# Second batch in units of 128, 256 and 128 tokens, halves of squares on GpSimd, and new orders on all queues

## The chip, the cores and the metric

One core of a Trainium2 chip runs the whole kernel. The metric is the device time of one execution in microseconds, median of several. The core has five engines with their own in-order instruction queues: TensorE (PE), VectorE (DVE), ScalarE (ACT), GpSimd (POOL) and SyncE (SP, which here issues almost all DMAs). They wait for each other through semaphores. In the traces PEld is the weight load of TensorE.

## The reference

The input is x, 2 x 512 x 256 in fp32. Three stages follow each other, each with a residual:

```
x = x + 0.5 * ffn(layernorm(x))      # int8-quantised 256x256 matmul
x = x + attn(layernorm(x))           # gated linear attention + gated MLP
x = x + 0.5 * ffn(layernorm(x))

def ffn(x):    x_q = round(x / x_scale)   # x_scale = max|x| per token / 127
               return (x_q @ w_q.T) * x_scale * w_scale + bias
def attn(x):   xn = rmsnorm(x) * ln1_w
               q, k, v, g = xn@Wq, xn@Wk*s, xn@Wv, xn@Wg+bg
               gk = log_sigmoid(xn@Wkg1@Wkg2 + bkg2) / 16
               S = S*exp(gk) + k v^T ; o = q S      # scan over the 512 tokens, 16 heads
               o = silu(g) * headnorm(o) ; x = x + o@Wo
               xn2 = rmsnorm(x) * ln2_w
               return x + (silu(xn2@W1) * (xn2@W3)) @ W2     # hidden 704
```

## The kernel before

The 1024 tokens are eight tiles of 128. They are grouped in six units, numbered 0 to 5, that hold 1, 1, 2 (first batch) and 2, 1, 1 tiles (second batch); a unit of one tile is called narrow here, one of two tiles wide. Every unit goes through the same stages, and each engine has a list of stages (`STAGES`), written out by hand as text, that it works through in exactly this order. A stage name is followed by its unit, and where needed by the pass (1 for the first quantised layer, 2 for the last) or by a part. So `xnT 1 3` is the transpose of unit 3's normed tokens for the attention, `sum 1 1` the second partial sum of unit 1.

The life of a unit: `bns`/`bna` (mean and variance on DVE, L1094, L1100), `cen` (ACT L696 or DVE L1116), `amax`, `rec`, `inv` (DVE), `round` (ACT L703 or DVE), `xqT` (PE transposes L904, then a copy on ACT L710 or DVE L1123), `ffn` (PE L926), `scale` and `ffn` on DVE (L1173, L1188). Then the norms of the attention: `nvar` (DVE), `nrs` (a -0.5 power, on ACT as Ln and Exp L716/L718 or on POOL), `norm1` (ACT L723, which needs `nt` and `nm` of POOL, or DVE L1194), `xnT` (PE L914, copy ACT L733). Then the projections `kz`, `v`, `q`, `g` (PE L856), the copy `v` of ACT (L780), and `load` on SP: eight DMAs per unit that spread v over the partitions (L499). POOL multiplies with the keys (`kv`, L608), DVE scans (`scan`, L1234 narrow, L1239 wide) and multiplies with the queries (`qs`, L1261); PE adds up (`sum`, L976). A narrow unit that is not the first of its batch also needs the small DVE operations `decayed` (L1207) and `carry` (L1215), two each, which bring in the state of the unit before it. Every narrow unit needs `reset` (L1201).

Then `osq` (ACT L800, squares), `var` (PE L991, head means of squares, two matmuls that add the two halves), `rln`/`rstd` (ACT), `og` and `on` (DVE), `wo` (PE L1002), `res` (DVE L1286), `sq` (ACT L822), `mrs` (ACT or POOL), `norm2` (ACT L835), `xnT 2`, `upa`/`upb` (PE L856), `silu` (ACT), `hid` (DVE L1312 and after), `down` (PE L1036), `x2` (DVE L1323), and the last quantised layer, which ends with `ffn 2` on DVE and the store. `skip` and `x2b` are plain additions that stand on POOL or DVE.

On PE every stage but `sum`, `q`, `down` takes the next of four PSUM banks in turn, and waits until the former content has been read. `warm` stages are matmuls whose result nobody reads.

The code already has a branch that was not used: with a `half u` stage on POOL, the two halves of the squares are added there and `var u` is one matmul.

```
halved = squares_halved(u)
if halved:
    pe.wait_ge(half_ready, sum(squares_halved(w) for w in range(u)) + 1)
...
parts = 1 if halved else 2
```

## Time and profile before

| | |
|---|---|
| runs | 143.63, 143.70, 145.34 us, median 143.7 |
| the profiled execution | 144.86 us, its span 143.1 us |
| PE | 124.9 us busy, 829 matmuls |
| PEld | 101.9 us |
| DVE | 117.8 us |
| ACT | 92.6 us |
| POOL | 83.1 us |
| granted TensorE clock | mean 0.971 |
| HBM | 4.68 MB read, 1.05 MB written |

The span runs from the first to the last instruction; the rest of the execution's time lies around it. Every fp32 matmul of the code is two MATMUL records in the trace. Busy times of PE are unions of records whose ends are modelled, so a busy PE need not be at its peak; the distance between the starts of matmuls says how fast it really goes.

### The profile page before, as it was taken

Reading aid. Unit: us, or ns where it says so; the run is one execution under the profiler, and the core shown is the slowest. Engines: PE = TensorE matmul, PEld = TensorE weight load, DVE = VectorE, ACT = ScalarE, POOL = GpSimd, SP = SyncE. Lnnn points to the kernel's source line nnn. Section 1 sums busy time; section 2 is a strip of 40 time slices with the busy share of each in tenths; the row PEclk is TensorE's granted clock in tenths of the full one; section 3 lists DMA queues with packets and bytes.
Section 4 is the critical chain, followed back from the end, with each engine's and each line's share of the span. In section 5 each row is a group of like instructions: output and inputs, shape, how many; then the busy total and the mean of one; then the engine's idle time right before and its main releaser. Section 6 shows DMA issues by size and latency. Waiting matters only on the chain. (4 is left out here: it accounts for less than half of the span.)

```text
span 143.1 us, 2909 instructions
## 1 busy us (share of the span) xinstructions
PE 124.9 (87%) x829; PEld 101.9 (71%) x829; DVE 117.8 (82%) x291; ACT 92.6 (65%) x229; POOL 83.1 (58%) x164
## 2 busy tenths in 40 slices
PE   0088779998999999999999999999999999999640
PEld 0043566995796779669999668779868879899420
DVE  1989669997999799999899999989974366674893
ACT  4599959979999940977459714967486162415650
POOL 4498977979951999949796302770300430646150
PEclk9999968999999999999999999999999999999985
DMA  4969406777989997018300740000000000000034
GB/s 113 296 154 297 155 5 145 172 175 178 189 226 260 266 249 207 2 25 199 74 0 9 178 113 0 2 7 0 0 0 0 0 5 0 0 9 28 5 112 147
DMA packets 14032, 14.31 MB, mean 100 GB/s; under 512 B 2928, under 2 KB 11456, under 8 KB 14016
## 3 DMA queue, kind: packets, MB, share of 16 engines
q1 hardware_dynamic: 13600, 13.73, 37.2%
q10 hardware_dynamic: 416, 0.39, 0.8%
q8 instruction: 7, 0.11, 0.3%
q14 instruction: 9, 0.07, 0.2%
HBM read 4.68 MB, written 1.05 MB: 40 GB/s over the span
## 5 line engine op out<-in xcount | busy, mean ns | idle before, releaser
L608 POOL TENSOR_TENSOR kv<-kv,k_sb 128x256 f32<-128x256 f32 (+1 forms) x48 | 42.3, 910 | 9.1 <-DMA kv<-v_sb 9.1
L856 PE MATMUL bank<-xT,w 128*128 128x128 f32 (+1 forms) x240 | 38.2, 311 | 0.2 <-DVE og L1279 0.2
L856 PEld LDWEIGHTS bank<-xT,w 128*128 128x128 f32 x240 | 34.0, 191 | 3.4 <-issue 0.8
L1239 DVE TENSOR_TENSOR_SCAN kv<-bank,kv 128x256 f32<-128x256 f32 x32 | 20.7, 700 | 1.0 <-POOL kv L608 1.0
L1234 DVE TENSOR_TENSOR_SCAN kv<-bank,kv 128x256 f32<-128x256 f32 x32 | 21.3, 715 | 0.0
L1036 PE MATMUL bank<-w,hid 128*128 128x256 f32 x80 | 20.0, 385 | 0.1
L1261 DVE TENSOR_TENSOR qs<-kv,bank 128x1024 f32<-128x1024 f32 x16 | 19.2, 1212 | 0.4 <-PE bank L976 0.2
L660 ACT ACT_TABLE_LOAD x15 | 19.2, 1283 | 0.3
L1036 PEld LDWEIGHTS bank<-w,hid 128*128 128x128 f32 x80 | 14.2, 190 | 3.2 <-issue 0.8
L845 ACT ACTIVATE sil<-bank 128x256 f32<-128x256 f32 (+1 forms) x12 | 5.3, 450 | 11.4 <-PE bank L856 11.4
L1312 DVE TENSOR_TENSOR hid<-sil,bank 128x256 f32<-128x256 f32 (+1 forms) x12 | 6.0, 503 | 5.5 <-ACT sil L845 2.7
L1173 DVE SCALAR_TENSOR_TENSOR bank<-bank,xs,half_ws 128x256 f32<-128x256 f32 x16 | 7.3, 485 | 3.2 <-PE bank L926 2.0
L856 PE MATMUL bank<-xT,wv 128*128 128x128 f32 (+1 forms) x48 | 9.1, 338 | 0.8 <-DVE x L1188 0.8
L634 POOL TENSOR_TENSOR x<-x,xin 128x256 f32<-128x256 f32 (+1 forms) x4 | 3.4, 866 | 10.5 <-DVE xin L1286 10.5
L976 PE MATMUL bank<-qs,pick 128*32 128x256 f32 x128 | 8.8, 386 | 0.3 <-DVE qs L1261 0.3
L856 PEld LDWEIGHTS bank<-xT,wv 128*128 128x128 f32 x48 | 7.7, 212 | 1.6 <-POOL wv L540 0.9
L733 ACT ACTIVATE xT<-bank,lnw 128x128 f32<-128x128 f32 (+1 forms) x22 | 7.6, 415 | 1.5 <-PE bank L914 1.5
L926 PE MATMUL bank<-wqT,xqT 128*128 128x256 bf16 x32 | 6.2, 317 | 2.6 <-ACT xqT L710 2.0
L600 POOL TENSOR_TENSOR rl<-lg,rl 128x128 f32<-128x128 f32 (+1 forms) x6 | 3.3, 550 | 9.0 <-ACT lg L762 7.0
L554 POOL TENSOR_SCALAR var<-mv 128x1 f32<-128x1 f32 (+1 forms) x12 | 2.5, 205 | 10.4 <-DVE mv L1100 9.7
L703 ACT ACTIVATE cen<-cen,rounder,inv 128x256 f32<-128x256 f32 x15 | 8.2, 592 | 0.1
L1002 PE MATMUL bank<-wo,og 128*128 128x256 f32 x32 | 8.1, 385 | 0.0
(128 smaller groups left out, 252.6 us busy)
## 6 DMA issues: line engine op xcount, KB each, us to landing
kv<-v_sb SPq DMA_DIRECT2D x32, 128.0 KB, 2.4
kv<-v_sb SPq DMA_DIRECT2D x16, 256.0 KB, 6.9
w<-L_attn_W SPq DMA_DIRECT2D x3, 640.0 KB, 6.6
x_in<-L_attn_x SPq DMA_DIRECT2D x4, 128.0 KB, 4.0
x_in<-L_attn_x SPq DMA_DIRECT2D x2, 256.0 KB, 4.7
out<-x_in SPq DMA_DIRECT2D x4, 128.0 KB, 1.7
out<-x_in SPq DMA_DIRECT2D x2, 256.0 KB, 2.2
w_in<-L_ffn_weight ACTq DMA_DIRECT2D x1, 256.0 KB, 3.5
```

What stands on the lines that cost most here:

```text
L608: pool.tensor_tensor(slot, slot, keys, ALU.mult).then_inc(kv_ready, 1)
L660: act.preload_act_table_set(TABLES[s[1]])
L703: ins = act.activation(cen[:, i, :], cen[:, i, :], ACT.Identity, scale=inv[:, st - 1, i:i + 1], bias=rounder[:, 0:1])
L733: ins = act.activation(xT[:, k, tokens(u)], pb[:, k * T:k * T + T], ACT.Copy, scale=lnw[:, st - 1, k:k + 1])
L856: mm = pe.matmul(dst, weights[k], xT[:, k, tokens(u)], start=(k == 0), stop=(k == KC - 1))
L976: mm = pe.matmul(bank[O_BANK][32 * i:32 * i + 32, columns], pick[:, par, :], qs[:, n % 2, i * 2 * P:i * 2 * P + 2 * P], start=(par == 0), ...
L1002: mm = pe.matmul(pb[:, i * D:i * D + D], og[:, u % 2, t * T + i * P:t * T + i * P + P], wo[:, t, :], start=(t == 0), stop=(t == 1))
L1036: mm = pe.matmul(pb[:, i * D:i * D + D], src[:, i * P:i * P + P], w2[:, c, :], start=(c == 0 and i == 0), stop=done)
L1173: ins = dve.scalar_tensor_tensor(out=pb[:, i * D:i * D + D], in0=pb[:, i * D:i * D + D], scalar=xs[:, st - 1, tile:tile + 1], in1=half_ws[ ...
L1234: dve.tensor_tensor_scan(slots, bank[u % 2][:, 0:2 * T], slots, firsts[0], ALU.mult, ALU.add).then_inc(scanned, 1)
L1239: dve.tensor_tensor_scan(slot, bank[u % 2][:, 0:T], slot, firsts[t], ALU.mult, ALU.add).then_inc(scanned, 1)
L1261: dve.tensor_tensor(dst, src, factor, ALU.mult).then_inc(qs_ready, 1)
```

## The change

The units of the second batch hold 1, 2, 1 tiles instead of 2, 1, 1. So unit 3 is narrow, unit 4 wide, and only unit 5 and unit 1 need `decayed` and `carry`. Four `half` stages (units 2 to 5) are added on POOL. The scale `xs` is one instruction per tile with two operands from memory, instead of a product `xm` and then a second instruction; `rho` likewise (`rt` is gone); `nt` and `nm` are not used any more, since all of `norm1` moves to DVE (before: units 1 to 4 on ACT). `nrs` of units 0 to 3 moves from ACT to POOL, `mrs 1` from ACT to POOL, `skip 3` and `skip 4` from DVE to POOL, `x2b 1` and `x2b 3` from POOL to DVE and `x2b 4` the other way, `xqT 2 2` to ACT. In the last layer DVE does `cen` of units 1, 2, 5 (before 1, 4), `round` of 2, 3 (before 4) and the copy `xnT 2` of 4, 5 (before 4). All five lists have a new order. On SP, `wv` and `wo` come right behind x, `w3` and `w1` follow, and `w2` (before: at the start) comes behind `load 2 6`.

```
-UNITS = [(0, 0, 1), (0, 1, 1), (0, 2, 2), (1, 0, 2), (1, 2, 1), (1, 3, 1)]
+UNITS = [(0, 0, 1), (0, 1, 1), (0, 2, 2), (1, 0, 1), (1, 1, 2), (1, 3, 1)]
...
     "sync": stages(
-        "x 0, x 1, x 2, x 3, x 4, x 5, small, wload wk, wload wv, wload wg, wload w1, wload wq, wload w2, load 0 "
+        "x 0, x 1, x 2, x 3, x 5, x 4, wload wv, wload wo, small, wload w3, wload w1, wload wq, wload wk, wload "
...
-                elif s[0] == "xm":
+                elif s[0] == "xs":
                     _, st, u = s
                     pool.wait_ge(pool_step, made["xp", st, u])
                     pool.wait_ge(amax_ready[st], u + 1)
-                    mark(pool.tensor_tensor(xs[:, st - 1, tiles(u)], amax[:, st - 1, tiles(u)],
-                                            var[:, st - 1, tiles(u)], ALU.mult), s)
-                elif s[0] == "xs":
-                    _, st, u = s
-                    pool.wait_ge(pool_step, made["xm", st, u])
-                    pool.tensor_scalar(xs[:, st - 1, tiles(u)], xs[:, st - 1, tiles(u)], 1.0 / QMAX, 1e-12, ALU.mult, ALU.max
-                                       ).then_inc(xs_ready[st], 1)
+                    for i in range(*tiles_of(u)):
+                        ins = pool.tensor_scalar(xs[:, st - 1, i:i + 1], amax[:, st - 1, i:i + 1],
+                                                 var[:, st - 1, i:i + 1], QMAX * 1e-12, ALU.mult, ALU.max)
+                    ins.then_inc(xs_ready[st], 1)
...
-                elif s[0] == "rt":
+                elif s[0] == "rho":
                     u = s[1]
                     pool.wait_ge(nrs_ready[u], 1)
-                    mark(pool.tensor_tensor(rho[:, tiles(u)], nvar[:, 1, tiles(u)], nrs[:, 1, tiles(u)], ALU.mult), s)
...
+                    for i in range(*tiles_of(u)):
+                        ins = pool.tensor_scalar(rho[:, i:i + 1], nvar[:, 1, i:i + 1], nrs[:, 1, i:i + 1],
+                                                 nrs[:, 0, i:i + 1], ALU.mult, ALU.mult)
+                    ins.then_inc(rho_ready, 1)
...
-                    act.activation(half_ws[:, :], pb[:, 0:D], ACT.Copy, scale=0.5).then_inc(ws_ready, 1)
+                    act.activation(half_ws[:, :], pb[:, 0:D], ACT.Copy, scale=0.5 / QMAX).then_inc(ws_ready, 1)
```

**First place: PE from the projections of unit 1 to the first sum.** Before, the first sum (`qs,pick`) comes directly behind `g` of unit 2, and the transposes `ident,cen` of units 3 and 4 (x6) stand behind it:

```order
L856 MATMUL bank<-xT,wv 128x256 x4
L856 MATMUL bank<-xT,wg 128x128 x4
L856 MATMUL bank<-xT,wg 128x256 x4
L976 MATMUL bank<-qs,pick 32x256 x8
L914 MATMUL bank<-ident,cen 128x128 x6
L856 MATMUL bank<-xT,wq 128x256 x2
```

In the changed kernel the rows in the same place are these:

```order
L847 MATMUL bank<-xT,wv 128x256 x4
L905 MATMUL bank<-ident,cen 128x128 x2
L847 MATMUL bank<-xT,wg 128x256 x4
L847 MATMUL bank<-xT,gw 128x256 x2
L847 MATMUL bank<-xT,wk 128x256 x2
L905 MATMUL bank<-ident,cen 128x128 x4
L967 MATMUL bank<-qs,pick 32x256 x8
L847 MATMUL bank<-xT,wg 128x128 x4
```

The transposes of units 3 and 4 (2 and 4) now stand ahead of the first sum.

**Second place: DVE around its first scan.** Before, the first scan (`kv<-bank,kv`) follows statistics alone, and the row with x7 is the rest of unit 0's scans:

```order
L1094 BN_STATS stats<-x 128x6 x2
L1201 MEMSET bank 128x1
L1100 BN_AGGR mv<-stats 128x2 x4
L1234 SCALAR_TENSOR_TENSOR kv<-bank,kv 128x256
L1108 TENSOR_SCALAR nvar<-mv 128x2
L1109 TENSOR_SCALAR nvar<-mv 128x2
L1108 TENSOR_SCALAR nvar<-mv 128x1
L1109 TENSOR_SCALAR nvar<-mv 128x1
L1234 SCALAR_TENSOR_TENSOR kv<-bank,kv 128x256 x7
```

In the changed kernel the norms (`cen<-x,mv,nrs`, L1185) stand before and between the scans:

```order
L1185 TENSOR_SCALAR cen<-x,mv,nrs 128x256 x2
L1085 BN_STATS stats<-x 128x6 x2
L1164 SCALAR_TENSOR_TENSOR bank<-bank,xs,half_ws 128x256
L1192 MEMSET bank 128x1
L1091 BN_AGGR mv<-stats 128x2 x2
L1185 TENSOR_SCALAR cen<-x,mv,nrs 128x256
L1225 SCALAR_TENSOR_TENSOR kv<-bank,kv 128x256
L1179 TENSOR_TENSOR x<-x,bank 128x256
L1099 TENSOR_SCALAR nvar<-mv 128x2
L1100 TENSOR_SCALAR nvar<-mv 128x2
L1225 SCALAR_TENSOR_TENSOR kv<-bank,kv 128x256 x3
L1192 MEMSET bank 128x1
```

DVE now carries the norms of units 1 to 4, and part of unit 5's statistics comes later.

**Third place: POOL ahead of the first halving.** Before, between the key products of unit 3 (`kv<-kv,k_sb`, 128x512 for a wide unit) POOL has this:

```order
L608 TENSOR_TENSOR kv<-kv,k_sb 128x512 x3
L593 TENSOR_TENSOR rho<-rho,nrs 128x2
L600 TENSOR_TENSOR rl<-lg,rl 128x256
L600 TENSOR_TENSOR rl<-lg,rl 128x128
L608 TENSOR_TENSOR kv<-kv,k_sb 128x512
L634 TENSOR_TENSOR x<-x,xin 128x256
```

And in the changed kernel (unit 3 is narrow, `mrs` is `mrs 1`, and `osq<-osq 128x256` is `half 2`):

```order
L599 TENSOR_TENSOR kv<-kv,k_sb 128x256 x4
L610 TENSOR_SCALAR mrs<-ssum 128x1
L612 TENSOR_TENSOR mrs<-mrs,half_exp 128x1
L583 TENSOR_SCALAR rho<-nvar,nrs 128x1 x2
L599 TENSOR_TENSOR kv<-kv,k_sb 128x256 x3
L625 TENSOR_TENSOR x<-x,xin 128x256
L599 TENSOR_TENSOR kv<-kv,k_sb 128x256
L591 TENSOR_TENSOR rl<-lg,rl 128x256
L604 TENSOR_TENSOR osq<-osq 128x256
```

The halving waits behind a `mrs` that ACT did before, the last four key products of unit 3 and `skip 1`.

## Rows read from the trace of the kernel before

**Rows 1.** The page: the span in 40 slices, busy tenths.
```profile
PE   0088779998999999999999999999999999999640
DVE  1989669997999799999899999989974366674893
```

**Rows 2.** Busy time by stretch: us, then busy us (x instructions) of each engine.
```profile
core 0: us, PE busy (x) PEld busy (x) DVE busy (x) ACT busy (x) POOL busy (x), PEclk, DMA share, GB/s
44.00:60.00 16.00, 15.19 (x122) 12.60 (x114) 14.96 (x26) 10.74 (x28) 14.14 (x15) 1.00 0.79 203
60.00:80.00 20.00, 19.93 (x154) 17.05 (x148) 19.26 (x37) 14.61 (x38) 14.65 (x21) 1.00 0.28 67
100.00:120.00 20.00, 19.86 (x117) 16.70 (x116) 11.94 (x26) 10.62 (x25) 4.27 (x10) 1.00 0.00 1
```

**Rows 3.** Timeline of PE: start us, us, instructions merged, idle before.
```profile
99.75 5.35 PE L856 MATMUL bank<-xT,w 128*128 128x256 f32 x24
...
125.72 4.63 PE L856 MATMUL bank<-xT,w 128*128 128x128 f32 x40
```

**Rows 4.** Busy time by stretch around the first projections, as rows 2.
```profile
14.00:16.00 2.00, 1.54 (x12) 0.88 (x10) 1.05 (x4) 2.00 (x6) 1.84 (x6) 1.00 0.80 260
...
18.00:19.00 1.00, 0.26 (x1) 0.29 (x2) 1.00 (x3) 1.00 (x5) 1.00 (x4) 0.91 0.02 8
...
20.00:21.00 1.00, 1.00 (x7) 0.81 (x6) 0.18 (x2) 0.26 (x1) 0.53 (x4) 0.50 0.00 0
21.00:22.00 1.00, 1.00 (x8) 0.75 (x6) 0.40 (x1) 0.93 (x6) 0.37 (x2) 0.50 0.00 0
```

**Rows 5.** Timeline of all engines, from unit 0's v to the first scan.
```profile
18.74 1.54 PE L856 MATMUL bank<-xT,wv 128*128 128x128 f32 x6 [0.79 <-DVE x L1188]
...
20.74 0.38 ACT L780 ACTIVATE v_sb<-bank 128x256 f32<-128x256 f32 x1 [1.69 <-PE bank L856]
...
26.24 0.67 DVE L1234 TENSOR_TENSOR_SCAN kv<-bank,kv 128x256 f32<-128x256 f32 x1
```

**Rows 6.** Timeline of PE, the transposes behind the first two sums.
```profile
35.73 0.63 PE L914 MATMUL bank<-ident,cen 128*128 128x128 f32 x4 [0.40 <-ACT gs L791]
```

**Rows 7.** Timeline of PE and DVE around unit 1's second sum.
```profile
43.80 1.07 PE L976 MATMUL bank<-qs,pick 128*32 128x256 f32 x16
...
42.06 1.22 DVE L1261 TENSOR_TENSOR qs<-kv,bank 128x1024 f32<-128x1024 f32 x1
...
47.25 2.67 DVE L1239 TENSOR_TENSOR_SCAN kv<-bank,kv 128x256 f32<-128x256 f32 x4 [1.00 <-POOL kv L608]
```

**Rows 8.** Single operations: x count, ns min/median/max; or busy us, mean ns.
```profile
L1194 DVE TENSOR_SCALAR cen<-x,mv,nrs x2: 407/409/411, 14.2 to 61.8; 128x256 f32<-128x256 f32 x2
...
L1207 DVE TENSOR_TENSOR bank<-kv,bank x6: 151/168/168, 32.9 to 93.0; 128x4 f32<-128x4 f32 x6
...
L600 POOL TENSOR_TENSOR rl<-lg,rl 128x128 f32<-128x128 f32 x4 | 1.8, 459 | 9.0 <-ACT lg L762 7.0 <-ACT rl L751 2.1
...
L600 POOL TENSOR_TENSOR rl<-lg,rl 128x256 f32<-128x256 f32 x2 | 1.5, 732 | 0.0
```

**Rows 9.** Timeline of ACT, PE and POOL from 58 to 63 us.
```profile
58.76 0.42 ACT L822 ACTIVATE squares<-xin 128x256 bf16<-128x256 f32 x1
...
59.70 0.64 PE L976 MATMUL bank<-qs,pick 128*32 128x256 f32 x8 [0.28 <-DVE qs L1261]
...
62.61 0.46 POOL L600 TENSOR_TENSOR rl<-lg,rl 128x128 f32<-128x128 f32 x1 [2.06 <-ACT rl L751]
```

**Rows 10.** Timeline of DVE, the end of the kernel.
```profile
133.42 0.42 DVE L1323 TENSOR_TENSOR x<-x,bank 128x256 f32<-128x256 f32 x1 [0.19 <-PE bank L1036]
133.76 0.42 DVE L1123 CAST xqT<-bank 128x512 bf16<-128x512 int16 x1
...
137.42 0.88 DVE L1173 SCALAR_TENSOR_TENSOR bank<-bank,xs,half_ws 128x256 f32<-128x256 f32 x2
...
140.48 0.42 DVE L1188 TENSOR_TENSOR x_in<-xin,bank 128x256 f32<-128x256 f32 x1
```

20 lines of the change are left out of this document (6 added, 14 removed), and 119 rows, old and new, of the table STAGES.

## The prediction

> **What bounds the kernel now.** First the page, in 40 slices [rows 1]: PE is at 9 tenths from the eighth slice (25 us) to the 37th, DVE at 9 tenths up to about slice 27 and then much less. So there are three stretches: a start in which no engine is full, a middle in which PE and DVE are both full, and a last third in which only PE is. The busy time by stretch says it in numbers [rows 2]: from 60 to 80 us PE is busy 19.93 us of 20 and DVE 19.26; from 100 to 120 us PE 19.86 and DVE 11.94.
>
> A busy PE may still run slowly, so the next view is the distance between its matmuls [rows 3]. Twenty-four records with 256 columns take 5.35 us; the last one is 0.39 us long, so the starts are (5.35 - 0.39) / 23 = 0.215 us apart; forty records with 128 columns take 4.63 us, less the last one's 0.28 and over 39, 0.11 us. A wide record costs about two narrow ones, so PE loses nothing by narrow units, and where it is full, the time that passes is its records times these distances.
>
> So the end is: the point at which PE is fed without pause, plus its work from there, plus its pauses, plus the tail from its last `down 5 2` (end 133.4 us) to the end of the span (143.1), 9.7 us.
>
> **The start.** PE computes `v 0` at 18.74 to 20.7 us, ACT sits idle 1.69 us for it, and DVE's first scan is at 26.24 [rows 5]. In that time the granted clock is 0.50 (the 1.2 GHz level) from 20 to 22 us, after PE had been only 0.26 us busy from 18 to 19; DVE is idle 0.95 us from 14 to 16, 0.82 from 20 to 21 and 0.60 from 21 to 22 [rows 4], 2.4 us in all. In the changed kernel `wv` arrives first of the weights, `vsum` and `wvc` stand early, and `v 0` stands ahead of `kz 0`; the second `warm` stage stands ahead of it too. Working through the new ACT list with the old durations I get the copy of `v 0` at about 19.5 instead of 20.7 us, and DVE no longer waits there. But DVE now does the norms of units 1 to 4, six tiles of 0.41 us [rows 8] that overlap by 0.08 (as the first two rows of [rows 10] do), 2.0 us. So DVE's lead over before is 2.4 - 2.0 = 0.4 us. Bounds: 0, if the norms do not overlap (2.4 - 6 x 0.41), and 1.2 us, by which v comes earlier. I take 0.4, since the idle time is measured and the norms' spacing nearly so. What leaves ACT here (norms, four `nrs` pairs) frees no more than this, as the scans wait for DVE.
>
> **To the second sum of unit 1.** Before, PE gets there late, and pauses on the way: behind the first sums stand the transposes of units 3 and 4, which wait for ACT until 35.73 [rows 6]; the two sums of unit 1 start together at 43.80, so the second at 44.3, while DVE had its `qs` ready at 43.28 [rows 7]. In the new order the transposes are ahead of the first sum, so this pause of 1.1 us goes, and I expect PE to arrive early and wait for DVE: at 43.28 - 0.4 = 42.9, 1.4 us before the old time. But it has done less by then: `kz 3` and `v 3` are narrow now, 16 records of 0.11 instead of 0.215 us, 1.7 us less; `g 3` and `g 4` together are the same. So PE has 1.7 us more to do behind this mark. From here the balance is -1.4 + 1.7 = +0.3 us.
>
> **Work of PE behind the mark.** All four halved `var` stages are behind it. `var` of a wide unit loses two records of 0.215, of a narrow one two of 0.11: 2 x 0.43 + 2 x 0.22 = 1.3 us less. `xqT 2 1` and `ffn 2 1` now stand ahead of `down 5 2` instead of behind it, four short records, 0.3 us more. -1.0 us.
>
> **The halvings on POOL.** Not in the trace of before. The nearest rows are the same addition of two halves in `gl`: 0.46 us for 128x128 and 0.73 for 128x256 [rows 8]. The sum takes 2 x 0.73 + 2 x 0.46 = 2.4 us of POOL, which is busy 14.65 of 20 us where they begin and 4.27 of 20 later [rows 2]. It is put between `osq` and `var`; behind `var` wait `rln`, `rstd`, `on`, `wo`. PE has `down 0 2` and `q 4` between the last sum of unit 2 and `var 2`, 4 + 4 records, 1.7 us, against 0.6 (the square of a wide unit, estimated from its 128x512 form) + 0.73 us plus hand-overs: covered by a hair. `var 3`, `var 4` and `var 5` have 2 to 4 us of cover. I cost it at nothing; the upper bound is 4 x 0.7 = 2.8 us, POOL late by one addition each time, the lower one nothing, as the work saved on PE is counted above. The Trainium skill (GPSIMD Engine Reference, 4.1 Engine selection) says to keep elementwise additions of two inputs on VectorE, as GpSimd is about twice as slow; that speaks against this move. By it the addition belongs on DVE; that the two narrow additions here take 0.46 us on POOL and a narrow product takes 0.41 on DVE is all that the rows can say to it.
>
> **Pauses of PE behind the mark.** DVE idles 1.0 us for POOL's `kv` before 47.25 [rows 7], where the loads of `wo` and `w3` (0.9 MB) had been put between `load 2 2` and `load 2 4`. They are at the start now, and `w2` comes only behind `load 2 6`. This gives DVE 1.0 us more lead; the two pairs of `decayed` and `carry` that go give 4 x 0.16 = 0.6 [rows 8], `hid 3 0` and the wide `x2 2` ahead of the last `qs` take 1.1. PE waits for DVE in this stretch at 59.7 [rows 9]; between 44 and 60 us it is not busy for 0.8 us [rows 2], and by the starts of its records, which leave out the modelled ends, its pauses from 44 us on come to about 2 us. I take 0.5 us off, near the one wait that names DVE (0.28 and the gaps at the sums beside it); bounds 2 off, all of them, and 1.5 more, the extra DVE work and POOL late. So `down 5 2` ends at 133.4 + 0.3 - 1.0 - 0.5 = 132.2 us.
>
> **The tail.** Before, `x2 5` ends at 133.84 and DVE is then full until 140.90 [rows 10], 7.06 us, and 2.2 us for the store follow. In the new list the copy `xqT 2 2` is gone (0.34), so are `scale` and `ffn` of unit 1, which stand before it now (0.45 + 0.33, by the distances in this stretch), and `cen 2 5` is added (0.35). 0.8 us less; bounds 0.3 (DVE waits for ACT's rounding of unit 5 instead) and 1.1.
>
> **The sum.** 143.1 + 0.3 - 1.0 - 0.5 - 0.8 = 141.1 us of span, 2.0 us less. The profiled execution (144.86) lies 1.2 us over the median of 143.7, the fastest runs just under it; I take the difference from the median: 141.7 us. About 2% (2.9 us, so 140.8) is what a measurement can tell from no change; the forecast is inside that.
>
> **The rivals.**
> *More comes through.* If PE's pauses behind the mark (2 us) go altogether and the earlier v gives the full 1.2 us, the result is 141.7 - 1.5 - 0.8 - 0.3 (tail) = 139.1 us. For it: six changes each take something off a queue that was full. Against it: DVE is nearly full up to 100 us and gets 2 us of norms. Chance 0.23; of the forecast's own range a small part lies below 140.8 too.
> *Nothing comes through.* The halving becomes the wait. POOL's `half 2` stands behind `mrs 1`, which waits for ACT's squares of unit 1, and behind four key products and `skip 1`. If each of the four `var` stages waits 0.5 us, the 2.0 us are gone: 143.7, up to 144.5. For it: POOL already waits 2.06 us for ACT at 62 us [rows 9]. Against it: for most units PE has other work ahead. Another way to the same end: the 2.4 us of halvings and the 2.0 us of `skip 3` and `skip 4` run on POOL beside a full DVE; if DVE's instructions stretched by half of that, 2.2 us, the gain would be gone too. The Trainium skill (GPSIMD Engine Reference, 8. Key points) states that the two engines share their SBUF interfaces, with contention where a DVE instruction has two SBUF inputs. Chance of the two together 0.18, of which 0.03 for the stretching.
> *Slower.* One mechanism: POOL's line. `mrs 1` now stands ahead of the last four key products of unit 3; before, those squares were ready at 59.3 us (the row at 58.76 of [rows 9] and 0.19 us for the sum). DVE needs the first of these products only after about 64 us, so there are 3.6 us of slack (the squares plus 0.2 + 0.75 us of POOL); each us by which ACT is later than that is a us of the scan chain and, since PE is fed by it, of the end. To be 2.9 us slower than before ACT would have to be 8.5 us late. Chance 0.05.
>
> **How the numbers follow.** Forecast 0.54 (its own range 140.4 to 143.0), more 0.23 (138.6 to 140.4), nothing 0.18 (143.0 to 145), slower 0.05. Under 140.8: 0.23 and 0.08 of the forecast, 0.31. Over 146.6: 0.05. The rest 0.64. The range 139.3 to 144.0 leaves a tenth on each side.
>
> **What would show it.** After: `v 0` copied by ACT near 19.5 us; PE without a pause between the first sums and the transposes of unit 3; a DVE scan of unit 2 without the 1.0 us wait; `var` x2 records for units 2 to 5 with no idle time before them; `down 5 2` at 132.2 us; 8.9 us from there to the end. Wrong would be: PE idle before `osq,headmean` rows behind POOL; PE idle before `qs,pick` rows by more than 2 us in all; the first scan of DVE later than 26.2 us; or a tail in which DVE waits for ACT.

## The result, and the profile after

The changed kernel takes 146.26 us (median of 20 runs, 144.75 to 148.14) beside 144.26 us of the kernel before (20 runs, 143.39 to 145.56): 1.0117 times as long, 95% interval 1.0090 to 1.0144. In a second measurement it was 145.89 beside 144.74 us, 1.0059 (1.0022 to 1.0096). The ratios are taken over the executions in the chip's faster state alone, so they differ a little from the quotients of the medians. So the change is slower by about 1%, where 1.4% faster was forecast, and the time lies above the forecast's range.

The execution profiled with the first measurement was the fastest of its 20. The rows here are those of the second measurement's profile (span 144.4 us, the same kernel; "after" below), which lies nearer the middle. The two differ in one thing: every mark from `v 0` on is 1.5 us later in the second.

The page of after, in 40 slices, beside [rows 1]:

```profile
PE   0067988999998989799999999999999999999810
...
DVE  2878799999999999999999999999959715178991
...
POOL 4299998989993997945529999081214371009640
PEclk9999999999999999999999999999999999999985
```

DVE is now at 9 tenths from the sixth slice (18 us) to the 29th without a break, where before it had slices at 6 and 7 until the 14th; PE is at 8, 8 and 7 in slices 13, 15 and 17 (43 to 61 us), where DVE is full. The start of the kernel has become DVE's.

Timeline of PE (start us, us, instructions merged, idle time before and what ended it), first in the start, then at unit 1's second sum and in unit 2:

```profile
9.33 1.17 PE L871 MATMUL bank<-wdiag,ones 128*128 128x256 f32 x2
11.87 0.59 PE L877 MATMUL bank<-ident,kg 128*16 128x128 f32 x2 [1.38 <-DMA kg<-L_attn_Wkg]
12.26 1.06 PE L917 MATMUL bank<-wqT,xqT 128*128 128x256 bf16 x4
...
45.31 0.64 PE L967 MATMUL bank<-qs,pick 128*32 128x256 f32 x8 [0.67 <-DVE qs L1252]
...
52.43 0.68 PE L847 MATMUL bank<-xT,w 128*128 128x128 f32 x4 [0.52 <-DVE hid L1303]
...
59.78 0.64 PE L967 MATMUL bank<-qs,pick 128*32 128x256 f32 x8 [0.37 <-DVE qs L1252]
60.82 0.64 PE L967 MATMUL bank<-qs,pick 128*32 128x256 f32 x8 [0.40 <-DVE qs L1252]
```

The first row with a wait is new: the gate's first factor `kg`, a small constant, is loaded behind `wv` and `wo` now, and `ffn 1 0` stands behind its transposes. At 45.31 PE arrives early and waits for DVE's product, as the prediction had it, but at 45.3 us and not at 42.9. The last two answer to [rows 9]: PE waits for DVE's products ahead of two sums of unit 2, not one.

DVE around the first scans, which answers to the scan in [rows 5] and to the norm in [rows 8]:

```profile
25.65 0.74 DVE L1185 TENSOR_SCALAR cen<-x,mv,nrs 128x256 f32<-128x256 f32 x1
26.34 0.69 DVE L1225 TENSOR_TENSOR_SCAN kv<-bank,kv 128x256 f32<-128x256 f32 x1
26.94 0.40 DVE L1179 TENSOR_TENSOR x<-x,bank 128x256 f32<-128x256 f32 x1
27.25 0.76 DVE L1099 TENSOR_SCALAR nvar<-mv 128x2 f32<-128x2 f32 x1
...
28.00 1.84 DVE L1225 TENSOR_TENSOR_SCAN kv<-bank,kv 128x256 f32<-128x256 f32 x3
29.77 0.84 DVE L1185 TENSOR_SCALAR cen<-x,mv,nrs 128x256 f32<-128x256 f32 x1
29.84 0.06 DVE L1192 MEMSET bank<- 128x1 f32 x1
30.52 0.82 DVE L1185 TENSOR_SCALAR cen<-x,mv,nrs 128x256 f32<-128x256 f32 x1
```

The norm (L1185) takes 0.74, 0.84 and 0.82 us where it took 0.41 before, and an addition over 2 values a partition (L1099) takes 0.76 us. They stand ahead of and between the scans, so the scan chain waits for them. POOL at the same time:

```profile
25.52 1.46 POOL L599 TENSOR_TENSOR kv<-kv,k_sb 128x256 f32<-128x256 f32 x2 [0.69 <-ACT k_sb L776]
26.97 0.33 POOL L583 TENSOR_SCALAR rho<-nvar,nrs 128x1 f32<-128x1 f32 x1
27.26 1.42 POOL L599 TENSOR_TENSOR kv<-kv,k_sb 128x256 f32<-128x256 f32 x2
28.63 0.46 POOL L591 TENSOR_TENSOR rl<-lg,rl 128x128 f32<-128x128 f32 x1
29.04 2.15 POOL L599 TENSOR_TENSOR kv<-kv,k_sb 128x256 f32<-128x256 f32 x3
```

Read the ends: the small addition begins at 27.25 and ends at 28.01, and the first of the two products that begin at 27.26 ends at 27.98 (0.73 us each); the last norm ends at 31.34, the last of the three products from 29.04 at 31.19.

Two other things stand in the same part of the trace. Beside POOL's small powers (`nrs`, `var`; one to four values a partition, 0.55 to 1.06 us each) a norm is not stretched: the one at 22.87 takes 0.40 us while such a power runs. And POOL now has three of these powers (`nrs` 1 to 3, 21.59 to 23.94 us, before the change on ACT) ahead of `gl 0` and of its first product, which begins 3.5 us after the end of the copy `v 0`; before it was 2.5 us.

**Where the time went.** Every profile of this study can be cut at the same six marks: the end of ACT's copy of `v 0`; of DVE's `qs 1 1`; of `qs 2 3`; of `x2 5`; of `ffn 2 5`; the end of the span. Lengths between them, in us, each from one profiled execution:

| kernel | to `v 0` | to `qs 1 1` | to `qs 2 3` | to `x2 5` | to `ffn 2 5` | last store | span |
|---|---|---|---|---|---|---|---|
| before | 21.1 | 22.2 | 18.6 | 71.9 | 7.1 | 2.2 | 143.1 |
| after | 22.0 | 23.2 | 17.8 | 72.2 | 6.4 | 2.8 | 144.4 |
| after minus before | +0.9 | +1.1 | -0.9 | +0.3 | -0.7 | +0.6 | +1.4 |
| small_first | 21.4 | 24.6 | 17.8 | 72.2 | 6.4 | 2.4 | 144.8 |
| start_fixed | 22.1 | 24.0 | 17.8 | 72.2 | 6.4 | 2.8 | 145.3 |
| norms_clear | 20.7 | 23.8 | 17.8 | 72.2 | 6.4 | 2.6 | 143.5 |
| no_halves | 21.1 | 23.2 | 17.8 | 72.9 | 6.4 | 2.7 | 144.1 |
| small_late | 21.4 | 21.7 | 18.1 | 71.9 | 7.1 | 2.2 | 142.4 |
| norm_dve | 21.0 | 23.4 | 18.0 | 71.9 | 7.1 | 2.2 | 143.4 |
| halves_three | 21.7 | 21.5 | 18.4 | 71.5 | 7.1 | 2.4 | 142.5 |
| fused_alone | 20.3 | 21.8 | 18.8 | 72.7 | 7.1 | 2.2 | 142.8 |

The five kernels with the changed order agree to 0.1 us in the third and fifth column, and to 0.1 in the fourth while they keep the halvings. What scatters is the first column: 20.2 to 22.3 us over all profiles, in either order (mean 21.0 of eleven with the old start, 21.4 of eight with the new). So of the +0.9 of the first column only about 0.4 shows in the means, which is within their scatter. The one kernel that was profiled twice, the changed one, differs by 1.5 us in this column and by 0.03 us at most in every other.

The +1.1 of the second column is a balance. From the end of the copy `v 0` to the first scan it is 0.8 us less (4.3 against 5.1). From the end of the first scan to the end of `qs 0 0` it is 2.4 us more (8.1 against 5.7). From there to `qs 1 1` it is 0.6 us less (10.1 against 10.7). The 2.4 us are two norms (1.5 us with their stretching, 0.65 without), the last addition of the first layer (0.3), `bns 1 5` (0.3), and 0.3 more for the small additions: about half is plain work that moved behind the first scan, about half is stretching.

### The profile page after: what moved, and what is told of

Its sections match the earlier page's. It is cut to its first block and busy times, and to the rows that moved or that the text cites. A ratio compares the mean times of both kernels' runs of the same rounds, so it can differ in the third digit from the quotient of the medians.

```text
span 143.0 us, 2858 instructions
## 1 busy us (share of the span) xinstructions
PE 123.5 (86%) x821; PEld 100.3 (70%) x821; DVE 122.8 (86%) x297; ACT 87.4 (61%) x208; POOL 89.9 (63%) x155
## 5 line engine op out<-in xcount | busy, mean ns | idle before, releaser
L1027 PE MATMUL bank<-w,hid 128*128 128x256 f32 x80 | 19.4, 384 | 0.0
L694 ACT ACTIVATE cen<-cen,rounder,inv 128x256 f32<-128x256 f32 x13 | 7.1, 592 | 7.0 <-DVE inv L1146 7.0
L813 ACT ACTIVATE squares<-xin 128x256 bf16<-128x256 f32 x8 | 3.3, 410 | 9.3 <-DVE xin L1277 9.3
L604 POOL TENSOR_TENSOR osq<-osq 128x256 f32<-128x256 f32 (+1 forms) x4 | 2.4, 590 | 10.5 <-ACT osq L791 10.5
L847 PE MATMUL bank<-xT,wg 128*128 128x128 f32 (+1 forms) x48 | 8.2, 316 | 0.4 <-ACT gs L782 0.3
L847 PE MATMUL bank<-xT,wv 128*128 128x128 f32 (+1 forms) x48 | 8.1, 311 | 0.0
L847 PEld LDWEIGHTS bank<-xT,wg 128*128 128x128 f32 x48 | 6.7, 191 | 1.5 <-issue 1.2
L557 POOL TENSOR_TENSOR var<-var,half_exp 128x1 f32<-128x1 f32 (+1 forms) x12 | 7.5, 628 | 0.2
```

The source lines that it names most:

```text
L557: mark(pool.tensor_tensor(var[:, st - 1, tiles(u)], var[:, st - 1, tiles(u)], half_exp[:, 0, 0:count(u)], ALU.pow), s)
L694: ins = act.activation(cen[:, i, :], cen[:, i, :], ACT.Identity, scale=inv[:, st - 1, i:i + 1], bias=rounder[:, 0:1])
L847: mm = pe.matmul(dst, weights[k], xT[:, k, tokens(u)], start=(k == 0), stop=(k == KC - 1))
L1027: mm = pe.matmul(pb[:, i * D:i * D + D], src[:, i * P:i * P + P], w2[:, c, :], start=(c == 0 and i == 0), stop=done)
```

## The experiments

**The changed kernel again** (nothing edited).

> The changed kernel once more, nothing edited, for a typical profile of it: the one shown with the result was the fastest of its 20 runs. Theory 1 (the early part: DVE carries the norms of units 1 to 4 as tensor_scalar from SBUF to SBUF beside a busy POOL, each stretched from 0.41 to as much as 0.84 us, so the scans and with them the first sums come late): ratio 1.012 to the kernel before; in a typical profile DVE's excess over the least durations of its forms stands again at 9 to 10 us against 6.7 before, and the first sums of unit 1 end no earlier than before (44.9). Theory 2 (the later part: the units of one, two and one tiles, the halvings, or the tail with the wide store late): same ratio, but the marks until 45 us agree with before, and the time goes after them. Theory 3 (no single place: transfers land later in some executions because the queue of SP is laid out anew): the profile shows the waits for DMA longer than in the fastest one, and the marks differ from it by over 1 us.

Measured: 1.0059 (1.0022 to 1.0096). The table gives +2.0 us in the first two stretches, -0.6 in the next two together, 0.0 in the last two. Theory 1 had the place, the scans and products of units 0 and 1; `v 0` is late too, as theory 3 says. Theory 2 is wrong: what comes after 45 us is on balance shorter, by 0.7 us.

**Early part of the one, later part of the other.** `early_old` and `late_old` join the sequences at 43.6 us on every queue.

> The changed kernel, but on every queue the sequence of the kernel before as far as it had come after 43.6 us (the end of unit 1's scans; norms of units 1 to 4 on ACT, weights in the old order), and the new sequence for the rest, with its units, halvings and tail; the added constant operations on POOL stay fused. Theory 1: the early loss is gone and the later gains (halving, tail 0.7) stay: 0.985 to 0.992 of before, 142.1 to 143.1 us. Theory 2: 1.01 to 1.015, as the changed kernel. Theory 3 (weights' order in the early queue): as theory 1, 0.985 to 0.992, so this run does not tell 1 and 3 apart.

> The mirror of the last: the new sequences as far as they had come after 43.6 us, and from there the order of the kernel before with its units 1, 1, 2, 2, 1, 1, without halvings and with its tail; the additions on POOL are fused. Theory 1: the early loss without the later gains: 1.015 to 1.025, 146.4 to 147.9 us. Theory 2: 0.995 to 1.003. Theory 3: as theory 1.

Measured: `early_old` 1.0086 (1.0055 to 1.0118), `late_old` 1.0048 (1.0016 to 1.0081). Both values lie between the ranges of the two theories, and both intervals reach into that of theory 2, so by the totals alone theory 2 is not excluded; the stretches decide. In the profiles `early_old` gains 0.9 us to `qs 1 1` against after's stretch (22.4) but takes 20.5 us for the next, against 17.8: at the seam `res 0` stands between scans, DVE waits 0.95 and 0.26 us for ACT, and the norm of unit 5 takes 1.30 us beside a wide product of POOL. `late_old` has 23.9 us to `qs 1 1`, and then 17.1, 71.9, 7.1 and 2.2. So the stretch to `qs 1 1` follows the early order; the totals carry the seam and say little. That `late_old` needs 17.1 us for unit 2 in the old units also says that the shorter third column does not come from the new units alone.

**The norms, both ways.** In the changed kernel back to ACT, and in the kernel before to DVE:

```
norm_act (changed kernel)
 vector: - norm1 1, norm1 2, norm1 3, norm1 4
 scalar: + norm1 1 (behind zabs 0), norm1 2 (zrelu 0), norm1 3 (zrelu 1), norm1 4 (xnT 1 3); perm behind xnT 1 2
 gpsimd: + nm 1, nm 2, nm 3 (behind their nrs), nm 4 (behind kv 0 7)
norm_dve (kernel before)
 scalar: - norm1 1, norm1 2, norm1 3, norm1 4     gpsimd: - nt 1..4, nm 1..4
 vector: + norm1 1 (behind nvar 2), norm1 2 (scale 1 3), norm1 3 (scan 0 2), norm1 4 (scan 0 6)
```

> The changed kernel with the norms of units 1 to 4 on ACT again, as activations with a bias that POOL makes (one to two tensor_scalar each), and the copies that order wg's columns moved behind the transposes of unit 2 as in the kernel before. Theory 1: DVE has 2.8 us less until the scans of unit 0 end (3.6 by the profile of the changed kernel: 0.40, 0.73, 0.74, and 0.84 and 0.81), first sums about 1.5 us earlier, and the time 0.988 to 1.0 of before. Theory 2: 1.008 to 1.015. Theory 3: 1.005 to 1.012. If ACT, which takes 2.9 us of norms, then makes the logits' chain late, the first scan of unit 0 begins later than 25 and the time stays above 1.01 though DVE has less to do; that would be a rival within theory 1.

> The kernel before with one part of the change alone: the norms of units 1 to 4 are computed by DVE (subtract, multiply from SBUF to SBUF), not by ACT, and POOL's four pairs that make their bias are left out. Theory 1: DVE gets 6 instructions, 2.5 us at 0.41 each and 3 to 4 us with the stretch beside POOL, of which 2.4 us of its idle time ahead of the first scan takes about half; first sums 1 to 2 us later, ratio 1.007 to 1.014. Theories 2 and 3: DVE has room there, and ACT is relieved by 3.3 us, so 0.99 to 1.002.

Measured: `norm_act` 1.0403 (1.0340 to 1.0466), `norm_dve` 1.0140 (1.0089 to 1.0191). The second is the clean one: one part of the change alone costs 1.4%, as much as the whole change or more, and its stretch from `v 0` to `qs 1 1` is 23.4 us, not 22.2. But most of that is not stretching. Its six norms take 0.38 to 0.41 us and once 0.60, and one small operation 0.77, together 0.8 us over their own times; the rest is the norms' own 2.4 us, of which half stands behind the first scan. The first fell to the rival named in it: the first scan begins at 27.6 us (it ends at 28.2) and `qs 1 1` ends at 51.1, in the profile of one of its longest executions. ACT waits there 2.2 us for PE, and DVE 3.0 us for ACT, so it is the order as a whole that no longer fits. In the new order the norms can't simply go back. Two rows of `norm_dve` on DVE, the pair of small operations `nvar`; the first begins as one of POOL's products is about to end, the second as the next begins:

```profile
27.52 0.15 DVE L1107 TENSOR_SCALAR nvar<-mv 128x2 f32<-128x2 f32 x1
27.58 0.77 DVE L1108 TENSOR_SCALAR nvar<-mv 128x2 f32<-128x2 f32 x1
```

**The two engines' common way, alone.** A kernel with no part of the work: DVE runs eight forms of instruction, five of each, first beside an idle POOL and then beside a chain of products.

> No part of the block's work: it loads the input, stores it unchanged, and in between DVE runs eight forms of instruction on 128 x 256 values, five of each, first with POOL idle and then beside a chain of POOL's products of two SBUF operands. Theory 1 (DVE and POOL exclude each other in some forms): with POOL idle the norm's form takes 0.40 us and the small one 0.15; beside POOL each ends with the end of the POOL instruction that was under way, or after it, 0.6 to 0.9 us each. Forms with one operand in PSUM, the scan, the sum with PSUM and the absolute maximum, keep their time to 5%. Sum of two SBUF operands: stretched if it is the second operand that takes POOL's way, unchanged if it is only the fast form. If instead it is bandwidth that they share, all forms are longer by some tens of per cent and none ends with a POOL instruction.

Measured, by line and form (busy us, mean ns of one):

```profile
L71 DVE TENSOR_SCALAR idle_norm<-src,one 128x256 f32<-128x256 f32 x5 | 1.7, 410 | 6.3 <-ACT bank L52 6.3
L92 DVE TENSOR_SCALAR busy_norm<-src,one 128x256 f32<-128x256 f32 x5 | 3.8, 826 | 0.0
...
L73 DVE TENSOR_SCALAR idle_tiny<-one 128x2 f32<-128x2 f32 x5 | 0.4, 166 | 0.0
L94 DVE TENSOR_SCALAR busy_tiny<-one 128x2 f32<-128x2 f32 x5 | 2.0, 478 | 0.0
...
L75 DVE TENSOR_TENSOR idle_add<-src 128x256 f32<-128x256 f32 x5 | 1.8, 425 | 0.0
L96 DVE TENSOR_TENSOR busy_add<-src 128x256 f32<-128x256 f32 x5 | 3.9, 835 | 0.0
...
L77 DVE TENSOR_TENSOR idle_addps<-src,bank 128x256 f32<-128x256 f32 x5 | 1.7, 421 | 0.0
L98 DVE TENSOR_TENSOR busy_addps<-src,bank 128x256 f32<-128x256 f32 x5 | 1.7, 408 | 0.0
...
L84 DVE TENSOR_TENSOR_SCAN idle_scan<-bank,src 128x256 f32<-128x256 f32 x5 | 3.0, 676 | 0.0
L105 DVE TENSOR_TENSOR_SCAN busy_scan<-bank,src 128x256 f32<-128x256 f32 x5 | 3.0, 662 | 0.0
```

Three forms are stretched to about twice or more: a tensor_scalar from SBUF to SBUF, large or small, and a sum of two SBUF operands. As soon as one operand is in PSUM, nothing happens (421 and 408 ns, the scan 676 and 662; the other forms with one, and the maximum of one SBUF operand, stay within 3% too). It is no sharing of bandwidth, for of the five additions over two values three take 0.68 to 0.70 us and two 0.16: an instruction waits until the other engine's ends. All five norms end 0.15 us behind the end of a product. The Trainium skill has this (SBUF — State Buffer, "Who interferes with whom"): DVE and GpSimd take a common pair of SBUF ports by an exclusive lock for a whole instruction, DVE where it runs in a two-port mode or has two SBUF operands, and who comes second waits. The rows agree for POOL's products and additions of 128 values a partition and more, in both directions: in `small_first` a norm that begins 0.07 us ahead of a product keeps 0.38 us, and that product takes 0.90 instead of 0.73. They do not show it for POOL's small powers: 34 norms that began beside one took 0.40 to 0.41 us in the profiles of all kernels. Nor does `nvar` of a single tile, one value a partition, lose anything beside POOL (0.12 to 0.16 us).

**The loads at the start.**

```
small_first (changed kernel)  sync: small moved from behind wload wo to behind x 4
start_fixed (changed kernel)  the same; vector: vsum behind amax 1 3, vneg behind ffn 1 0; gpsimd: wvc behind xv 1 4
small_late  (kernel before)   sync: wload wv, wload wo moved ahead of small
```

> The changed kernel with one line of SP's queue moved: the small constants (the gate's two factors, its bias, the norm weights) are loaded right behind the inputs, ahead of wv and wo, as in the kernel before. In the changed kernel's profiles TensorE waits at the transposes of the gate's first factor for its DMA (pause of 1.00 us in the fastest run, 1.80 in the typical one, none in the kernel before, where it is loaded 2 us earlier), and ffn 1 0 stands behind it. Theory 3 (the load order at the start): the pause is gone, ACT copies v 0 at 19.5 to 20.5, all marks stand 1.0 to 1.8 us earlier, ratio 0.992 to 1.0, and the times scatter less. Theory 1 (stretched norms on DVE): v 0 comes earlier but the first scan and the sums do not by over 0.4 us, ratio 1.003 to 1.009. Theory 2 (the later part): the same shift of the marks as theory 3 as far as 45 us, of which under 0.5 arrives at the end.

> The kernel before with one part of the change alone: wv and wo are loaded ahead of the small constants. Theory 3: TensorE pauses 1.0 to 1.8 us at the transposes of the gate's first factor and the end comes 0.8 to 1.6 us later, ratio 1.005 to 1.011. Theories 1 and 2: the pause may be there, but the time changes by under 0.3 us, ratio 0.998 to 1.002.

> The changed kernel with the small constants loaded ahead of wv and wo, and with what uses wv moved later as well: DVE's two sums behind the maxima of units 2 and 3, POOL's correction of wv behind the variances. Theory 3 (the start's loads): no wait of TensorE for the gate's factor and none of DVE for wv; v 0 is copied at 19.8 to 20.8 in a typical run (22.0 before), 1.0 to 1.5 us come through to the products of unit 2 and to the end: ratio 0.996 to 1.003. Theory 1 (collisions of DVE and POOL): v 0 comes earlier, but the last product of unit 2 still ends at 61.5 to 63.0 since DVE sets the pace from 25 us on: 1.004 to 1.010.

Measured: 1.0177 (1.0136 to 1.0217), 1.0004 (0.9968 to 1.0040) and 1.0150 (1.0102 to 1.0199). Theory 3 falls as the main cause; but the two edits of the new order lie above all theories' ranges too. The wait for `kg` does go, but in `small_first` DVE then waits for `wv`, since `vsum` stands early in its queue:

```profile
10.82 0.69 DVE L1070 TENSOR_REDUCE vsum<-wv_in 128x32 f32<-128x512 f32 x1 [1.23 <-DMA wv_in<-L_attn_Wv]
```

and with that wait gone too (`start_fixed`) the kernel is no faster. In both the stretch from `v 0` to `qs 1 1` has grown, to 24.6 and 24.0 us, against 23.2 in after. In both DVE stands idle 0.7 us right ahead of the first scan, which begins as POOL's first product has ended. In `small_first` the shifted instructions also meet other work of POOL: three of the small operations `nvar` took 0.71 to 0.78 us, one in after. In `start_fixed` the stretching comes to less than in after (1.4 and 1.8 us over the own times), but the granted clock is 0.50 (the 1.2 GHz level) from 20 to 23 us. In the old order the same late load of the small constants makes PE wait 1.15 us for `kg` and costs nothing at the end. What it is worth by itself in the new one is not settled.

**The norms of units 3 and 4 out of POOL's way.**

```
norms_clear (changed kernel)
 vector: norm1 3 behind norm1 2; - norm1 4      scalar: + norm1 4 ahead of g 2      gpsimd: + nm 4 behind kv 0 7
```

> The changed kernel with the norm of unit 3 one place earlier on DVE, where POOL is between its products, and the norm of unit 4 on ACT, in its wait ahead of g 2. Theory 1: the norm of unit 3 takes 0.41 and not 0.74 us, the two of unit 4 (1.65 us) are gone from DVE, and the last product of unit 2 ends 1.5 to 2.0 us earlier against the first scan; ratio 0.993 to 1.0. If ACT's 1.1 us then delay k 2 and with it POOL's products of unit 2, half of it: 1.0 to 1.006. Theory 3: as the changed kernel, 1.006 to 1.012.

Measured: 1.0049 (1.0010 to 1.0087), hardly better than the changed kernel's 1.0059, which was measured on another chip, and within both intervals. The norm of unit 3 took 0.40 us, those of unit 4 had left DVE, yet `v 0` to `qs 1 1` is 23.8 us. Two things ate the gain. DVE reached the first scan sooner and waited there for POOL's first product, and the collisions came back on other instructions:

```profile
25.84 0.69 DVE L1225 TENSOR_TENSOR_SCAN kv<-bank,kv 128x256 f32<-128x256 f32 x1 [0.81 <-POOL kv L599]
...
26.75 0.72 DVE L1099 TENSOR_SCALAR nvar<-mv 128x2 f32<-128x2 f32 x1
27.39 0.77 DVE L1100 TENSOR_SCALAR nvar<-mv 128x2 f32<-128x2 f32 x1
```

and `res 0` came late (DVE idle 0.4 us for it), behind the 1.1 us more on ACT. So my size for it, 1.5 to 2.0 us, was wrong. In this order POOL's list up to its first product, with the three powers for `nrs` in it, is as late as DVE's, so relief of DVE ahead of the first scan comes through only in part. No run takes these powers back to ACT by themselves, so what they cost is open.

**The halvings.**

```
no_halves    (changed kernel)  gpsimd: - half 2, half 3, half 4, half 5
halves_alone (kernel before)   gpsimd: + half 2 (behind gl 4), half 3 (ahead of gl 5), half 4 (ahead of rho 5), half 5 (ahead of skip 5)
                               tensor: var 2 moved behind upa 1 0
halves_three (kernel before)   gpsimd: + half 3, half 4, half 5, as above
```

> The changed kernel without the four halvings on POOL: the variance is the product of both halves of the squares again, 4 matmuls a unit and not 2. By my prediction's step the halvings save 1.3 us of TensorE, so this run is 1.1 to 1.4 us slower than the changed kernel: 1.015 to 1.021 of before. If TensorE's work is not what the later part waits for (theory 2: units in which it waits for DVE's products), under 0.5 us: 1.004 to 1.010. If POOL's 2.9 us of halvings cost more than they save, it is faster than the changed kernel: below 1.003.

> The kernel before with one part of the change alone: the squares' halves of units 2 to 5 are added on POOL, each at a place where POOL was idle (var 2 stands one group of w1 later on TensorE so that it does not wait). By my prediction's step: 2 of 4 matmuls less in two units of 256 tokens... here units 2 and 3 are the wide ones, 0.22 us a matmul, and 4 and 5 at 0.11: 1.3 us off TensorE's work. If TensorE's work is what the time behind the first sums consists of, ratio 0.990 to 0.994 and the end of the last product of TensorE before the tail 1.3 us earlier; if DVE's products and sums set the pace there, 0.996 to 1.001. From the changed kernel with and without halves, where the stretch from the sums of unit 1 to the last addition of the second block shrank by 0.7 us (89.3 and 90.0), I expect 0.993 to 0.996.

> The kernel before with the halvings of units 3, 4 and 5 alone, each in a wait of POOL, and TensorE's order unchanged. TensorE has 0.22 x 2 + 0.11 x 4 = 0.9 us less to do, behind the last product of unit 2, where it is busy 10 of 10 us. If that stretch is TensorE's, 0.5 to 0.9 us: ratio 0.994 to 0.997, from the last product of unit 2 to the second addition of unit 5 71.0 to 71.4 us against 71.9. If the sums wait for DVE there, no gain: 0.999 to 1.001, and the pauses ahead of sums grow by what is saved.

Measured: `no_halves` 1.0178 (1.0129 to 1.0227), `halves_alone` 1.0166 (1.0087 to 1.0245), `halves_three` 1.0008 (0.9976 to 1.0040; medians 144.56 and 145.03). In the changed kernel they are worth 0.7 us in the stretch of PE (72.9 to 72.2), and no matmul of `var` waits for POOL. The other 0.6 us of the 1.3 stand ahead of the `wo` products of units 4 and 5: PE gets there sooner and loses 0.35 and 0.31 us, in `no_halves` 0.0 and 0.08. One of the two in after:

```profile
98.43 1.99 PE L993 MATMUL bank<-wo,og 128*128 128x256 f32 x8 [0.19 <-DVE og L1270]
```

In the old order three of them save 0.4 us there where 0.9 of work is left out. `halves_alone` is spoiled by my move of `var 2`, which turned the rotation of PSUM banks:

```profile
68.15 1.97 PE L1002 MATMUL bank<-wo,og 128*128 128x256 f32 x8 [2.13 <-DVE hid L1312]
```

**Units and fused operations.**

> The kernel before with the units of one, two and one tiles in the second batch, otherwise its own order (the sums, resets and carries moved only as far as the new widths ask), and the constants' operations fused as in the next run. Two decays and two carries of DVE (0.6 us) go away; the sums of unit 4 come in four groups and its variance later. If the units are what loses time: 1.005 to 1.015. If they are neutral or gain, as the prediction had it (0.5 us): 0.995 to 1.003. In an order made for the other units it can be slower for that alone, so only a gain or no change settles it.

> The kernel before with one part of the change alone: the pairs of POOL operations for the scales, for rho and for the norms' bias become one tensor_scalar a tile. All of them lie in POOL's idle time: 0.998 to 1.002 by every theory; if the longer tensor_scalar with two pointer operands (0.3 us a tile in the changed kernel against 0.19 and 0.23 for the pair) stood on the chain of the first units, up to 1.005.

`fused_alone` leaves out `xm`, `nt` and `rt` and takes the changed kernel's operations; `units_alone` has in addition the new `UNITS`, no decay and carry of unit 4, and sums 3 0, 3 1 and 4 0 to 4 3. Measured: 1.0669 (1.0594 to 1.0745) and 1.0045 (1.0005 to 1.0086). The first says only that the old order does not fit the new units; whether these by themselves gain or lose stays open. The second holds a lesson, though its time is not shorter: its `qs 1 1` was 1.2 us earlier than before (42.1; 0.9 of it is the scattering first column), its span 0.3 us shorter. PE gave the rest back at one place:

```profile
62.38 0.41 PE L905 MATMUL bank<-ident,cen 128*128 128x128 f32 x2 [0.83 <-ACT rl L742]
```

The bank of these transposes is emptied by ACT's `zrelu 4`, which an earlier DVE does not bring forward.

**Towards a better kernel.**

```
best       halves_three, and  tensor: xqT 2 1 behind upa 5 0, ffn 2 1 behind upb 5 2
           scalar: round 2 1 ahead of silu 5 0, xqT 2 1 behind it, xqT 2 2 (from vector) behind round 2 3
           vector: scale 2 1, ffn 2 1 behind hid 5 0
load_moved halves_three, and  sync: wload wo, wload w3 from between the loads of unit 2 to behind load 0 7
mix        early_old with vector: res 0 ahead of qs 1 1; scalar: osq 1 ahead of norm2 0; tensor: xnT 2 0 behind var 1;
           sync: wo, w3 as in load_moved; the last store issued by ACT
```

> The last kernel with an edit to the tail: the rounding, transposes and product of unit 1 of the second layer move ahead of the last products of TensorE, into DVE's wait of 2.2 us, and the copy of unit 2's transposes goes from DVE to ACT. DVE has 1.3 us less behind the last addition of unit 5; that stretch of 7.1 us then has the chain of unit 5 itself as its bound, 6.1 to 6.4 us. With the halvings 1.2 to 1.8 us off: ratio 0.988 to 0.993. If the product of unit 1 makes TensorE wait ahead of the last products, 0.994 to 0.998.

> The kernel before with the three halvings and with wo and w3 loaded behind the last spread of unit 0, not between those of unit 2. If the loads are what POOL waited for: its product kv 2 4, which came 4.4 us behind kv 2 2, follows it directly, no wait of 1.0 us in the scans of unit 2, from the last product of unit 1 to the last of unit 2 17.2 to 17.8 us and not 18.4 to 18.6, and with the 0.4 us of the halvings a ratio of 0.990 to 0.995. If it was the order of the units: 18.4 to 18.6 us there and 0.997 to 1.001. If w3's 640 KB make the spreads of unit 1 late: the stretch from v 0 to the last product of unit 1 grows by as much and nothing is left.

> Early part of the kernel before (norms on ACT) until unit 1's scans, then the changed kernel's order with its units, halvings and tail, with the squares of unit 1 ahead of the norm of unit 0 on ACT, wo and w3 loaded behind the spread of unit 0, and the last store issued by ACT and not by SP. By the stretches measured so far: start 21.0, unit 0 and 1 21.8, unit 2 17.8, TensorE 72.2, additions 6.4, last store 2.2 to 2.8: 141.4 to 142.0 us of span, 143.2 to 143.8, ratio 0.989 to 0.994. If the seam makes unit 2 long again (20.5 in the first such run): 1.0 to 1.008. Last store: 2.2 us if it had waited in SP's queue behind the wide one, 2.6 to 2.8 if both share the DMA engines.

Measured: 1.0062 (1.0020 to 1.0104), 1.0181 (1.0127 to 1.0235), 1.0477 (1.0430 to 1.0525). None beats the kernel before; `halves_three` equals it. In `best` the additions at the end do shrink, 7.1 to 6.6 us, but the stretch of PE grows to 73.5: it waits 1.14 us for `hid`, as its rival said, though the time lies above the rival's range as well. In `load_moved` and `mix` the loads of `wo` and `w3` hold up the spread of unit 1, on POOL in `load_moved`:

```profile
35.74 0.73 POOL L608 TENSOR_TENSOR kv<-kv,k_sb 128x256 f32<-128x256 f32 x1 [3.91 <-DMA kv<-v_sb]
```

`kv 2 4` then follows `kv 2 2` directly, yet unit 2 takes 18.8 us: the 0.9 us that the changed kernel gains there is not shown to come from the loads. The last store of `mix`, on ACT's queue, took 2.9 us from the end of `ffn 2 5`: so SP's queue was not what it waited for. The wide store that starts 0.9 us ahead of it is a candidate, not a shown cause: with it the last stretch was 2.4 to 2.9 us in eight profiles and 2.2 in two with the same 0.9 us (`early_old`, `units_alone`); without it 2.2, once 2.4. The last issues of after:

```profile
out<-x_in SPq DMA_DIRECT2D x2, 256.0 KB, 2.9
out<-x_in SPq DMA_DIRECT2D x2, 128.0 KB, 2.7
```

(KB each, median us from issue to landing; in the kernel before the same pairs took 2.2 and 1.7.)

## Why the prediction was wrong, point by point

The sum said -2.0 us; the two profiles differ by +1.4. Cut at the same marks, the 3.4 us between them lie so.

- **The start and DVE's lead: -0.4 said, +2.0 measured.** This is the step that failed: the sum set DVE's norms against its idle time and took 0.4 us of lead from it. `qs 1 1` was to end at 42.9 us and ended at 45.3, in the fastest execution at 43.8. Of the 2.0 us, 0.9 stand ahead of `v 0`, where executions scatter by as much. The other 1.1, with the scans and products of units 0 and 1, came out alike in three profiles (23.2 us in both of the changed kernel and in `no_halves`). Four things in it. `v 0` was to be copied at 19.5 us; it was at 20.1 in the fastest run and 21.6 here, against 20.7 before. I had worked through ACT's list with the old durations, and SP's list not at all: nobody asked when `kg` lands. `kg`'s wait is 1.4 us of PE, though no run shows that it costs anything at the end. Second, "2.4 us of idle time less 2.0 us of norms" set the norms against idle time ahead of the first scan; but those of unit 4, the last addition of the first layer and `bns 1 5` stand behind it. From the end of the first scan to the end of `qs 0 0` DVE takes 8.1 us where it took 5.7. In the fastest execution the first scan was even 1.4 us earlier than before (24.8 against 26.2), and `qs 1 1` still 0.5 us later. Third, the size of a norm: 0.41 us came from two rows, one beside a small power of POOL and one with POOL idle [rows 8]; beside POOL's products three of the six took 0.74 to 0.84, and a small addition 0.76. Fourth, the `nrs` that move to POOL were put at nothing ("frees no more than this, as the scans wait for DVE"): they stand ahead of POOL's first product, this begins 1 us later behind `v 0` than before, and in `norms_clear` DVE waits 0.8 us for it. `norm_dve` prices the norms' move at 1.2 us in this stretch and 1.4% (0.9 to 1.9) of the time.
- **The idle time, and the clock in it.** "The idle time is measured" was true of one execution. In it the granted clock was at its 1.2 GHz level from 19 to 22 us [rows 4], and 1.4 of the 2.4 us of idle time stand in one wait of DVE for PE there. The row of before, then that of small_late, which has the old order and a granted clock of 1.00 from 14 to 28 us:

```profile
21.60 1.27 DVE L1173 SCALAR_TENSOR_TENSOR bank<-bank,xs,half_ws 128x256 f32<-128x256 f32 x3 [1.42 <-PE bank L926]
```

```profile
21.43 1.27 DVE L1173 SCALAR_TENSOR_TENSOR bank<-bank,xs,half_ws 128x256 f32<-128x256 f32 x3 [0.18 <-PE bank L926]
```

  With this wait at 0.2 the sum's own step reads 1.2 - 2.0, 0.8 us of delay and no lead. It is not the change that lifts the clock. Busy time from 18 to 27 us, in after and in small_late:

```profile
18.00:27.00 9.00, 7.72 (x62) 6.63 (x63) 8.77 (x33) 7.36 (x22) 8.20 (x14) 1.00 0.35 83
```

```profile
18.00:27.00 9.00, 7.67 (x60) 6.33 (x60) 8.37 (x36) 7.86 (x26) 7.66 (x22) 1.00 0.43 102
```

  `norm_dve` and `fused_alone`, in the old order, are at 1.00 there too, and `start_fixed`, in the new one, is at 0.50 from 20 to 23 us. Against small_late the stretch from `v 0` to `qs 1 1` is 1.5 us longer in the changed kernel, not 1.1.
- **From `qs 1 1` to `x2 5`: -0.8 said, -0.6 measured.** (From 42.9 to 132.2 and 0.4 for `x2 5`, against 43.3 to 133.8.) The sum held, its terms did not. The halvings bring 0.7, not 1.3: PE's work fell by 1.3, but 0.6 of it comes back ahead of the `wo` products of units 4 and 5. The wait of 1.0 us for `kv` did go, as did decay and carry, and unit 2 is 0.9 us shorter on DVE. But PE waits 1.3 us in the last three of the rows shown above, since DVE, not PE, sets the pace until `qs 2 3`; the work it does not do in these pauses is left for the stretch in which it is full, which is 0.3 us longer in spite of the halvings.
- **The halvings on POOL, at nothing**: right so far as no `var` has idle time for POOL ahead of it. The sentence of the Trainium skill against the move (GPSIMD Engine Reference, 4.1 Engine selection) did not decide here: without the four additions on POOL the stretch of PE is 0.7 us longer.
- **The tail: -0.8 said, 0.0 measured.** The additions are 0.7 shorter, as worked out. The store behind them is 0.6 longer, a term that I had copied from the old trace as "2.2 us for the store". The unit ahead of the last is wide now and its 256 KB start 0.9 us before the last; that this is the reason is not shown.
- **The rivals.** The one that happened stood under "nothing comes through", as instructions of DVE that stretch beside a busy POOL, with a chance of 0.03, and I had priced it for `skip` and the halvings, over the wrong stretch. It is no stretching by a share but a wait for the other's end, it hits only some forms, and the change moved six instructions of just such a form, and more work of POOL, into the start. It is also only about half of the loss between the first scan and `qs 0 0`; that plain work behind the first scan costs its full time stood in none of the rivals. The slower rival, POOL's line through `mrs 1`, did not happen. Of the signs of being wrong one came up, and only in the slower of the two profiles: the first scan later than 26.2 us (26.3; 24.8 in the fastest). PE's waits ahead of sums came to 1.4 us, under the 2 us named. The list had no sign for the end of `qs 0 0`, where the loss shows.

## What to carry to other kernels

A duration read from a trace belongs to what the other engine did then: before moving an SBUF-to-SBUF tensor_scalar (or a sum of two SBUF operands) to DVE, look whether POOL runs a product or a sum of full tiles beside it, and if it does, let it end only when that instruction of POOL has ended (beside products of 0.73 us in a row, 0.8 us for each norm instead of 0.4); one operand in PSUM kept DVE free of this in every form tried here. Take idle time from more than one execution, since part of it can be the clock's. Set moved work against idle time only on the same side of the instruction that starts the chain, and walk through the DMA queue as through every other: who waits for each load that now stands later, and how large is the transfer ahead of the last store. Where two engines arrive at the same instruction almost together, as DVE and POOL at the first scan here, relief of one moves the wait to the other. A small saving is real only where its engine is the one waited for: in `fused_alone` `qs 1 1` stood 1.2 us earlier, and 0.3 us reached the end of the span.
